# Expert bias loaded and turned earlier, dispatch jobs on two alternating sets of four banks, and the last batch's tied logits kept in SBUF

**Profile.** How to read it: one execution, slowest core, us unless ns; L and a number is a source line. 1 busy time by engine, 2 the same in 40 slices (tenths; PEclk the granted TensorE clock), 3 DMA queues, 4 the chain that set the end, 5 groups by cost and what they waited for, 6 DMA issues and landing times.

```text
span 254.6 us, 8017 instructions
## 1 busy us (share of the span) xinstructions
PE 236.4 (93%) x3352; PEld 206.0 (81%) x3352; DVE 174.0 (68%) x395; ACT 120.7 (47%) x237; POOL 58.1 (23%) x66
## 2 busy tenths in 40 slices
PE   7899889999999999999999999979876979889995
PEld 7899679998888998888799889858665879876662
DVE  3646725787857777966788785797975366666773
ACT  5553644355451455634245546174576244553331
POOL 8802401223611112540113361153200000000000
PEclk9999999999999999999999999999999799999999
DMA  6933968830049822015900595754996000002222
GB/s 200 355 49 90 314 186 155 233 130 3 0 102 186 198 100 82 4 23 153 158 1 3 214 399 138 170 80 109 215 214 129 5 3 5 3 3 82 85 82 86
DMA packets 36153, 30.20 MB, mean 119 GB/s; under 512 B 21542, under 2 KB 32022, under 8 KB 36118
## 3 DMA queue, kind: packets, MB, share of 16 engines
q1 hardware_dynamic: 32822, 28.90, 44.4%
q10 hardware_dynamic: 3296, 0.79, 1.6%
HBM read 23.28 MB, written 4.35 MB: 109 GB/s over the span
## 4 chain that ended last, share of the span: by engine, by line
PE 73%; SPq 9%; DVE 6%; DMA 4%; issue 4%; ACT 1%; POOL 0%; DVEq 0%
PE bank L386 23%; PE bank L376 19%; PE bank L723 6%; SPq L321 5%; PE bank L485 5%; PE bank L467 4%; PE bank L704 4%; PE bank L752 4%; DMA f_bias_sb<-L_ffn_bias 4%; PE bank L651 3%; PE bank L499 2%; SPq L274 1%; PE bank L521 1%; PE bank L526 1%; PE bank L523 1%
## 5 line engine op out<-in xcount | busy, mean ns | idle before, releaser
L1371 POOL TENSOR_TENSOR score<-score,row_max 128x512 f32<-128x512 f32 x16 | 16.8, 1049 | 70.7 <-DVE row_max L1073 70.7
L1019 DVE TENSOR_TENSOR xT_low<-bank,xT_high 128x512 fp32r<-128x512 f32 x32 | 20.6, 686 | 17.2 <-ACT xT_high L794 17.0
L794 ACT CAST xT_high<-bank 128x512 fp32r<-128x512 f32 x32 | 17.4, 595 | 18.7 <-PE bank L376 18.7
L815 ACT COPY h<-bank 128x256 f32<-128x256 f32 x16 | 6.0, 373 | 25.0 <-DVE stat L1029 25.0
L376 PE MATMUL bank<-ident,x_sb 128*128 128x128 f32 x128 | 17.0, 275 | 0.5 <-ACT f_biasT L790 0.4
L1330 DVE COPY mixed<-bank 128x512 f32<-128x512 f32 x16 | 11.1, 692 | 8.4 <-PE bank L376 8.4
L790 ACT COPY mixed<-bank 128x512 f32<-128x512 f32 x16 | 9.4, 586 | 15.4 <-PE bank L376 15.4
L376 PE MATMUL bank<-ident,interT_a 128*128 128x128 f32 x64 | 15.6, 285 | 0.9 <-DVE interT_b L772 0.9
L467 PE MATMUL bank<-k_bd,q_eo 128*32 128x128 f32 x512 | 15.6, 274 | 0.0
L376 PEld LDWEIGHTS bank<-ident,x_sb 128*128 128x128 f32 x128 | 14.1, 141 | 1.8 <-issue 1.6
L723 PE MATMUL bank<-inner_bd,f_sb 64*128 64x128 f32 x256 | 15.1, 274 | 0.0
(11 more groups left out here) (159 smaller groups left out, 591.7 us busy)
## 6 DMA issues: line engine op xcount, KB each, us to landing
x_sb<-x SPq DMA_DIRECT2D x16, 512.0 KB, 5.7
f_sb<-L_ffn_f SPq DMA_DIRECT2D x32, 128.0 KB, 4.4
v_bd<-v_scratch SPq DMA_DIRECT2D x16, 136.0 KB, 4.3
v_scratch<-v_sb SPq DMA_DIRECT2D x8, 256.0 KB, 2.2
f_early<-L_ffn_f SPq DMA_DIRECT2D x4, 512.0 KB, 5.4
out<-y_sb SPq DMA_DIRECT2D x16, 128.0 KB, 1.7
k_bd<-kT SPq DMA_DIRECT2D x14, 128.0 KB, 2.6
v_bd<-v_scratch SPq DMA_DIRECT2D x14, 120.0 KB, 3.1
```

Source lines behind the costliest of these rows:

```text
L794: nc.scalar.copy(dst, bank[i][:, :]).then_inc(high_done[i] if done is None else done, 1)
L1019: nc.vector.tensor_tensor(dst, bank[i][:, :], high_part.bitcast(F32), ALU.subtract).then_inc(copied[i], 1)
L1371: nc.gpsimd.tensor_tensor(rows, rows, row_max[:, t, :].unsqueeze(2).broadcast_to([P, 16, KEYS]), ALU.subtract).then_inc(shifted, 1)
```

**Old kernel.**

| | us |
|---|---|
| median of 3 runs (255.96 to 258.26) | 256.2 |
| the profiled execution's own time | 256.52 |
| its span in the trace | 254.6 |
| PE busy | 236.4 (93%) |
| DVE busy | 174.0 (68%) |
| ACT busy | 120.7 (47%) |
| granted TensorE clock, mean | 0.993 |
| issue of x of batch 1 by SyncE (four loads) | 23.61 to 25.46 |

**Computes.**

```python
# x: (4, 512, 256, 4); all in float32
h = einsum('bhid,oi,od->bho', x, weighted_sum, weight)            # token product
h = h + attn(layernorm(h))     # 16 heads of 16, each query sees 13 neighbours, relative bias, softmax, projection
z = layernorm(h).reshape(4, 16, 32, 256)                           # b, g, t, d: groups of 32 tokens
logits = einsum('bgtd,des->bgtes', z, controller) + linspace(0, 1e-6, 32)[:, None, None]
perm = (logits == max(logits, axis=t))                             # one token for each group, expert and set
dispatched = einsum('bgtd,bgtes->bgesd', z, perm)
inner = relu(einsum('bgesd,desf->bgesf', dispatched, f1) + bias)   # bias: the expert bias, (32, 4, 32)
out = h + einsum('bgesd,bgtes->bgtd', einsum('bgesf,esfd->bgesd', inner, f2), perm)
```

**Modification.** The four loads of the expert bias move ahead of the controller's load, behind the loads of the relative biases. TensorE turns the bias behind the token products of batch 0, and VectorE, not ScalarE, reads it out, ahead of the norm of the last tile. XN0 gives the two banks' job numbers behind that. In the dispatch stage jobs 3 to 7 use the sets 6, 7, 3, 2 / 1, 4, 5, 6 / 7, 3, 2, 0 / 1, 4, 5, 6 / 7, 3, 2, 0, and VectorE reads columns 0 and 1 of each, ScalarE 2 and 3. The logits of batch 3 with the tie added go into SBUF, so that bank 2 is free behind that addition; the selection of batch 3 is turned in bank 0, between jobs 3 and 4.

```diff
--- before.py
+++ after.py
@@ -47,6 +47,7 @@
 PREP = (1, 0)
 HIGH0 = (0, 0)
 X0 = (0, 0)
+XN0 = (5, 4)
 WIDE0 = 2
 QKV_BANK = (4, 6, 5)
 SBUF_FROM, SBUF_TO = 2 * 1024, 229344
@@ -200,7 +201,7 @@
         att_high_done, proj_high_done = sem("att_high_done"), sem("proj_high_done")
         early2_added, early2_rstd, stat2_done, aggr2_done, eps2_added, rstd2_ready = (sem(n) for n in ("early2_added", "early2_rstd", "stat2_done", "aggr2_done", "eps2_added", "rstd2_ready"))
         xn2_ready = sem("xn2_ready")
-        tied, gmax_done = sem("tied"), sem("gmax_done")
+        tied, gmax_done, last_picked = sem("tied"), sem("gmax_done"), sem("last_picked")
         f1_loaded = [sem(f"f1_loaded{i}") for i in range(4)]
         f2_loaded = [sem(f"f2_loaded{i}") for i in range(4)]
         halves_ready, inner_even, inner_odd = sem("halves_ready"), sem("inner_even"), sem("inner_odd")
@@ -226,7 +227,7 @@
         PERM_TURN = L01 - 2
         L2 -= 1
         XN_TURN = (PREP[0] + L01 + 4, PREP[1] + L01 + 4)
-        ROUTE2, PERM2, ROUTE3, PERM3 = (3, L3), (3, L3 + 1), (2, L2 + 2), (2, L2 + 3)
+        ROUTE2, PERM2, ROUTE3, PERM3 = (3, L3), (3, L3 + 1), (2, L2 + 2), (0, XN_TURN[0] + 2)
 
         def last_att(t):
             return (0, PREP[0] + L01 + 2 + t // 2) if t % 2 else (2, L2 + t // 2)
@@ -234,12 +235,12 @@
         def last_proj(t):
             return (1, PREP[1] + L01 + 2 + t // 2) if t % 2 else (4, LW + 2 + t // 2)
 
-        ROW_BANKS = ((4, 5, 6, 7), (4, 5, 6, 7), (0, 1, 4, 5), (6, 7, 3, 0), (1, 4, 5, 6), (7, 3, 0, 1), (4, 5, 6, 2), (7, 3, 0, 1))
-        ROW_JOB0 = (XN_TURN[0] + 1, XN_TURN[1] + 1, L2 + 4, L3 + 2, LW + 4, LW + 2, LW, LW)
+        ROW_BANKS = ((4, 5, 6, 7), (4, 5, 6, 7), (0, 1, 4, 5), (6, 7, 3, 2), (1, 4, 5, 6), (7, 3, 2, 0), (1, 4, 5, 6), (7, 3, 2, 0))
+        ROW_JOB0 = (XN_TURN[0] + 1, XN_TURN[1] + 1, L2 + 3, L3 + 2, LW + 4, LW + 2, LW, LW)
 
         def row_tile(i, c):
             k = ROW_BANKS[i][c]
-            return k, ROW_JOB0[k] + sum(k in banks for banks in ROW_BANKS[:i])
+            return k, ROW_JOB0[k] + sum(k in banks for banks in ROW_BANKS[:i]) + (1 if k == PERM3[0] and i > 2 else 0)
 
         def perm_rows(b):
 
@@ -251,7 +252,7 @@
             n = 2 * (rnd - 2) + k
             return f1_early[:, rnd, k, :, :] if rnd < 2 else f1_late[:, n, :, :] if n < 3 else f1_last
 
-        ROW_END = [ROW_JOB0[k] + sum(k in banks for banks in ROW_BANKS) for k in range(8)]
+        ROW_END = [ROW_JOB0[k] + sum(k in banks for banks in ROW_BANKS) + (1 if k == PERM3[0] else 0) for k in range(8)]
         MIX0 = [n + (2 if k in (4, 5) else 0) for k, n in enumerate(ROW_END)]
         COMB0 = [n + jobs for n, jobs in zip(MIX0, (6, 6, 5, 5, 0, 0, 5, 5))]
 
@@ -321,6 +322,9 @@
                         sp.dma_start(dst, src).then_inc(tab_loaded, 16)
                         runs += 1
                     q += n
+            for q4 in range(4):
+                sp.dma_start(f_bias_sb[q4:SLOTS:4, :].rearrange("g (j f) -> g j f", j=2),
+                             f_bias.rearrange("e s f -> (e s f)").rearrange("(g j q f) -> q g j f", j=2, q=4, g=8)[q4]).then_inc(f_bias_loaded, 16)
             sp.dma_start(ctl_sb[:, :, :], controller.rearrange("(k p) e s -> p k (e s)", p=P)).then_inc(ctl_loaded, 16)
             sp.wait_ge(bd_zeroed, 2)
             sp.dma_start(bass.AP(v_scratch.tensor, 0, [[C, PAD], [(SEQ + PAD) * C, 2], [1, C]]),
@@ -332,9 +336,6 @@
             sp.dma_start(bias_tab[0:32, 0, :], bass.AP(tab_scratch.tensor, 0, [[256, 32], [1, 256]])).then_inc(tab_spread, 16)
             sp.dma_start(bias_tab[96:128, 3, :], bass.AP(tab_scratch.tensor, 2 * 32 * 256, [[256, 32], [1, 256]])).then_inc(tab_spread, 16)
             load_x(1, X0[1])
-            for q4 in range(4):
-                sp.dma_start(f_bias_sb[q4:SLOTS:4, :].rearrange("g (j f) -> g j f", j=2),
-                             f_bias.rearrange("e s f -> (e s f)").rearrange("(g j q f) -> q g j f", j=2, q=4, g=8)[q4]).then_inc(f_bias_loaded, 16)
             spread_kv(0, WIDE0, 4, True)
             for b in range(2):
                 j01, j2, j3, jw = jobs_in(b)
@@ -505,9 +506,10 @@
 
                 if b < 2:
                     pe.wait_ge(copied[2], jobs_in(b)[1] + 9)
+                elif b == 2:
+                    pe.wait_ge(copied[ROUTE2[0]], ROUTE2[1] + 1)
                 else:
-                    k, routed = (ROUTE2, ROUTE3)[b - 2]
-                    pe.wait_ge(copied[k], routed + 1)
+                    pe.wait_ge(last_picked, 1)
                 turn4(i, job, [permT[:, t * P:(t + 1) * P] for t in range(4 * b, 4 * b + 4)])
 
             def turn_att(b, t, i, job):
@@ -565,6 +567,8 @@
                 if t > 0:
                     first_token_products(t, 1)
                 first_token_products(t, 2)
+            pe.wait_ge(f_bias_loaded, 64)
+            turn4(0, X0[0] + 4, [f_bias_sb[0:32, :]])
             for n in (1, 0, 2):
                 turn_qkv_weights(n)
             pe.wait_ge(proj_turned, 2)
@@ -573,17 +577,15 @@
                 pe.wait_ge(xn_ready, t + 1)
                 for i in range(2):
                     if t == 0:
-                        room(i, X0[i] + 4)
+                        room(i, XN0[i])
                     last = nc.tensor.transpose(bank[i][:, t * P:(t + 1) * P], xn[:, t, i * P:(i + 1) * P], ident[:, :])
                     if t == TILES - 1:
                         last.then_inc(filled[i], 1)
-            wide_first(2, HIGH0[0] + 5, after(X0, 5), WIDE0)
+            wide_first(2, HIGH0[0] + 5, after(XN0, 1), WIDE0)
             for r in (3, 0, 1):
                 wide(r, WIDE0)
             for t in range(TILES):
                 value_rows(t, 2, 2)
-            pe.wait_ge(f_bias_loaded, 64)
-            turn4(0, X0[0] + 5, [f_bias_sb[0:32, :]])
             turn_x(1, 0, after(PREP, jobs_in(0)[0]))
             scores(0, WIDE0 + 1, (0, 1, 2))
             for b in range(3):
@@ -677,11 +679,9 @@
             turn_perms(2, *PERM2)
             dispatch(2)
             dispatch(3)
-            dispatch(4)
             turn_perms(3, *PERM3)
-            dispatch(5)
-            dispatch(6)
-            dispatch(7)
+            for i in range(4, 8):
+                dispatch(i)
 
             def all_dispatched(half):
                 for i in range(half, 8, 2):
@@ -903,7 +903,7 @@
             act.wait_ge(filled[7], 2)
             nc.scalar.copy(flat(w_proj_high[:, :, :]), bank[7][:, :]).then_inc(proj_high_done, 1)
             for i in range(2):
-                high(i, X0[i] + 4, xnT_high[:, i, :])
+                high(i, XN0[i], xnT_high[:, i, :])
             qkv_high(2)
             act.wait_ge(ctl_loaded, 16)
             nc.scalar.copy(ctl_high[:, :, :], ctl_sb[:, :, :]).then_inc(ctl_high_done, 1)
@@ -918,7 +918,6 @@
             act.wait_ge(q_consts, 3)
             queries(0, WIDE0)
             queries(1, WIDE0)
-            take(0, X0[0] + 5, f_biasT[:, :], bank[0][:, 0:32])
             for b in range(3):
                 j01, j2, j3, jw = jobs_in(b)
                 ja, j2a, j3a = j01 + 4, j2 + 2, j3 + 2
@@ -985,12 +984,9 @@
             take_dispatched(act, nc.scalar.copy, 1, (0, 1, 2))
             keep_perms(2, *PERM2)
             take_dispatched(act, nc.scalar.copy, 2, (0, 1, 2))
-            take_dispatched(act, nc.scalar.copy, 3, (0, 1, 3))
-            take_dispatched(act, nc.scalar.copy, 4, (1, 3))
             keep_perms(3, *PERM3)
-            take_dispatched(act, nc.scalar.copy, 5, (0, 2))
-            take_dispatched(act, nc.scalar.copy, 6, (1, 3))
-            take_dispatched(act, nc.scalar.copy, 7, (1, 3))
+            for i in range(3, 8):
+                take_dispatched(act, nc.scalar.copy, i, (2, 3))
 
             def odd_experts(rnd):
                 qs = slice(8 * rnd, 8 * rnd + 8)
@@ -1171,6 +1167,8 @@
             nc.vector.bn_aggr(mean_var[:, 3, :], stat[:, 3, :]).then_inc(aggr_done, 1)
             dve.wait_ge(aggr_done, 5)
             nc.vector.tensor_tensor(var_eps[:, 3:4], mean_var[:, 3:4, 1], var_eps[:, 3:4], ALU.add).then_inc(eps_added, 1)
+            dve.wait_ge(filled[0], X0[0] + 5)
+            nc.vector.tensor_copy(f_biasT[:, :], bank[0][:, 0:32]).then_inc(copied[0], 1)
             normalise_first(3, rstd_ready)
             qkv_weights(1)
             qkv_weights(0)
@@ -1298,15 +1296,19 @@
             take_xn(high_in(3))
             route_pick(2, ROUTE2[0])
             take_dispatched(dve, nc.vector.tensor_copy, 1, (3,))
-            route_ties(*ROUTE3)
-            route_max(3, ROUTE3[0])
-            route_pick(3, ROUTE3[0])
+            k, job = ROUTE3
+            logits = flat(score[:, 0, :, :]).rearrange("p (g t) -> p g t", t=GROUP)
+            dve.wait_ge(filled[k], job + 1)
+            nc.vector.tensor_tensor(logits, by_group(k), tie[:, :].unsqueeze(1).broadcast_to([P, SEQ // GROUP, GROUP]),
+                                    ALU.add).then_inc(copied[k], 1)
+            dve.wait_ge(copied[k], job + 1)
```

(11 more changed lines are left out.)

**Predicted.** The prediction took TensorE, busy for 236.4 of 254.6 us, as the bound, so only its waits could be won. It summed 256.2 - 0.4 (start) - 0.9 (dispatch banks) = 254.9 us, range 253.2 to 256.5.

**After the run.** Run time went up by 0.75%.

The changed kernel takes 258.8 us (median of 20 runs, 256.74 to 263.06), the kernel before 256.77 us in runs on the same chip. The ratio is 1.0075 (95% interval 1.0053 to 1.0098), or 256.77 x 0.0075 = 1.9 us more. The ratio leaves out the changed kernel's two slowest executions (260.81 and 263.06 us), so it is a little under the ratio of the medians. The profiled execution took 259.34 us with a span of 257.4 us. A turn in the text is a transpose on TensorE.

A forecast was written before the change was run, and what follows sets the result against it.

The forecast's parts named there:

- the bias turn costs 1.37 us ahead of the first x tile: Start: TensorE's 0.76 us bias wait, 0.37 us copy wait and 0.24 us turn, 1.37 us together, are taken out.
- x is issued 1.9 us later, the keys land 1 us later, and 0.4 us of gain is left: Start: four bias issues ahead of x of batch 1 delay it and the spread keys, leaving 0.4 of 1.37 us.
- the new banks give 0.8 to 0.9 us: Dispatch stage: jobs 3, 4 and 7 wait for banks; disjoint sets start job 7 at 194.2 instead of 195.02 us.
- where it is in the program: Dispatch stage, inside job 7: the 1.41 us issue pause is no bank wait and stays; without it, 253.5 us.
- The way to a slower time that the prediction named: Keys delayed the full 1.9 us, first scores 1 us later, job 7's pause growing by the banks' gain: 257.2 us.

**Why the prediction was wrong.**

The forecast was 254.9 us, 1.3 us faster than 256.2 us; the kernel became 1.9 us slower than the 256.77 us that the kernel before took beside it (ratio 1.0075, 1.0053 to 1.0098). **The main cause is the place of the four small bias loads in SyncE's queue. They stand ahead of x of batch 1, so x is issued 2.34 us later, the spread keys behind it land later, TensorE idles, and its clock then falls to half.** Moving only those loads in the kernel before, nothing else, gave a ratio of 1.0082 (1.0045 to 1.0119), all of the loss. Putting the start back with the new banks kept gave 0.9992 (0.9958 to 1.0027). Issuing the same loads on ScalarE's queue, with the early turn kept, gave 0.9967 (0.9934 to 1.0000).

**The step "the bias turn costs 1.37 us ahead of the first x tile": right for the profiled execution.** The first x tile went from 37.67 to 36.48 us. The turn and VectorE's copy cost nothing that showed: with x issued on time the first scores began at 37.39 instead of 38.66 us. But 0.76 of the 1.37 us was a wait read from one execution. With the old start and only the dispatch part changed, the weight load of the bias turn waited 0.24 us and the first scores began at 37.92 us, so the early turn is worth about 0.5 us in such an execution.

**The step "x is issued 1.9 us later, the keys land 1 us later, and 0.4 us of gain is left": mis-sized, and this turned the sign.** x came 2.34 us later (25.95 instead of 23.61 us). The scores began at 40.14 us, 1.48 us later than before, where the forecast had 0.4 us sooner: a term wrong by 1.9 us. The failed term is the 1 us that the keys were to land later. With the bias loads on ScalarE's queue x was issued at 23.64 us and the keys let the scores start at 37.39 us; in the changed kernel they did so at 40.14 us, 2.75 us later for an x that was 2.31 us later. The keys were issued only 0.35 us later (31.75 instead of 31.40 us), into a queue that x has filled, so the delay of x goes through to them in full; the old start had only 38.66 - 37.39 = 1.27 us of room for it. This is read from times of issue and landing: no run delays x alone. How the rings share the engines the Trainium skill has in "DMA: Bandwidth & Descriptors", section "Queues, rings and completion order": each engine takes the descriptors of one queue in ring order and alternates between queues packet by packet. The trace agrees as far as it goes: the keys on SyncE's own queue, behind x, went from 3.7 to 6.2 us to landing (median of two), those on ScalarE's queue, from which the forecast took its 4.4 us, only from 4.4 to 4.5.

**The clock was in no term of the sum.** TensorE was idle from 37.5 to 40.1 us; the granted clock was 0.53 and 0.50 in the stretches behind it (1.2 GHz, the lower of its two levels), and the first 128 score products took 5.36 instead of 3.70 us: 1.66 us, more than the late start itself. With 22 dummy turns in the idle stretch the keys were as late (scores at 40.57 us), but the clock stayed at 1.00 there and the scores took 3.70 us. The ratio fell to 1.0020 (0.9991 to 1.0049), 1.4 us less. That need not all be the clock's: in the profiled execution the scores ended 1.23 us sooner, and `expand` began another 1.18 us sooner behind the first dispatch job, behind a changed pause there. No run separates the two, so the clock's price rests on the 1.66 us read from the rows. The Trainium skill describes in "TensorE: Matmul & The Clock Gate", section "What's actually happening", a gate with two levels that falls when the engine has been idle and rises when it is busy, and whose phase isn't tied to the kernel. The trace agrees on the levels: 1.00 up to the end of the wait, 0.50 to 0.53 behind it. On the phase the runs agree. The same two waits of TensorE near 167 us (1.04 and 0.66 us) were followed by a clock of 1.00 in the kernel before and by 0.66 from 170 to 175 us in the kernel with dummy turns. And of the changed kernel's 18 executions in the ratio the seven with a mean granted clock of 0.992 or more have a median of 257.43 us, the eleven at 0.987 or less 259.4 us. A mean of 0.993 already holds one low stretch: the profiled execution of the kernel before has one around `expand` (0.72 from 195 to 200 us), the changed kernel's (0.987) that one and the one in the scores.

**The step "the new banks give 0.8 to 0.9 us": right where it was worked out, lost behind it.** Job 7, the last dispatch job, began 1.08 us sooner, counted from the first (15.43 instead of 16.51 us). The step that failed was to leave the 1.41 us pause inside job 7 "where it is in the program". It grew to 2.24 us, so `expand` began only 0.37 us sooner. TensorE resumed 2.7 to 3.0 us behind one packet of the instruction queue. With the f2 loads under way that packet passed 15.4 to 16.1 us behind the first dispatch job, with old banks or new, when f2's traffic ran out; only in the kernel with dummy turns, whose program is longer ahead of this place, did it pass at 14.0 us, about 1 us ahead of that. With three quarters of the f2 loads (4 MB, the second weights of the experts) held back until `expand` had run its first pass, the packet passed at 11.9 and 12.8 us, job 7 ran without a pause, and the new banks began `expand` 1.06 us sooner than the old. So TensorE there waited for its instructions, as far as the rows tell, and the f2 traffic made that wait longer: holding it back removed the pause with old banks and with new. Whether the packet waits for the end of the traffic or is only slowed by it stays open, since no row tells when it was asked for. That it came at 14.0 us in a longer program suggests that the place in the program counts too.

**The way to a slower time that the prediction named was the right one.** It had the scores 1 us late and the pause of job 7 growing by what the banks gave, and came to 257.2 us; both happened (1.48 us, 0.83 us). It lacked the clock, and the range ended at 256.5 us, below this way's own 257.2 us.

In numbers, for the pair of profiled executions: 1.48 us of late scores and 1.66 us of clock make 3.14 of the 3.30 us lost ahead of the first dispatch job; 0.37 us come back by `expand`; 2.8 us are left at the end. Over many executions the loss is 1.9 us; they differ in how long the clock was low (mean 0.980 to 0.998 in the changed kernel).

**What to carry to other kernels.**

On an engine that issues its DMAs in program order, as SyncE here, the price of a small load is its issue time (about 0.7 us each here, 2.9 us for 16 KB), and everything behind it pays: look at the large load behind it and at what waits for that, and put small loads on a queue that has room (here ScalarE's, with a ratio of 0.9967 instead of 1.0075). Where a change makes TensorE wait as it did here (2.6 us), count the wait and then the chance that the products behind it run at half clock; if the wait can't be removed, dummy products in it can keep the clock, as the 22 turns did here. A pause that the profile calls issue isn't a fixed cost at a fixed place: see when its instruction packet passed and which transfers were running before crediting a gain ahead of it.

**What the runs showed of the hardware that was not expected.**

- An idle stretch of TensorE of 2.5 to 2.6 us was followed by a granted clock of 0.50 to 0.56 for over 3 us. In one run the clock was still 1.00 in the first products behind the wait (40.10 to 41.70 us) and 0.53 only after; in the other it was 0.53 at once.
- A low clock also followed shorter gaps, and not each time. Behind two waits of 1.04 and 0.66 us near 167 us the clock was 1.00 in the kernel before and 0.66 from 170 to 175 us in the kernel with dummy turns. In the kernel before it was 0.72 from 195 to 200 us, around gaps of 0.55 and 1.41 us in the dispatch stage; with only the bias loads moved, where the second gap was 0.98 us, it stayed at 1.00.
- After the one packet of the instruction queue TensorE resumed 2.7 to 3.0 us later in all six kernels with a pause in job 7. The pause lasted 0.98 to 2.24 us, depending on when TensorE had arrived and when the packet passed.
- With the f2 loads (4 MB, about 210 GB/s) running, that packet passed 3.3 to 3.5 us later than with three quarters of them held back (with old banks 16.1 against 12.8 us behind the first dispatch job, with new ones 15.4 against 11.9).
